# Attention with expert routing on one core: the routing's products and marks move from VectorE to POOL

### What is the reference?

```python
x = x + xattn(layernorm(x), ctx_1024, ctx_1024, mask, Wq, Wk, Wv, Wo, 16)
xt = layernorm(x).reshape(-1, D)
scores = jax.nn.sigmoid(xt @ gate_w.T)
biased = scores + gate_b
_, idx = lax.top_k(biased, 4)
w = jnp.take_along_axis(scores, idx, axis=-1)
w = w / jnp.sum(w, axis=-1, keepdims=True) * 2.5
comb = jnp.zeros((T, 16)).at[jnp.arange(T)[:, None], idx].add(w)
y = sum(comb[:, e:e+1] * (silu_and_mul(xt @ w13[e].T) @ w2[e].T) for e in range(16))
x = x + y + silu_and_mul(xt @ w13_s.T) @ w2_s.T
```

### What was edited?

In all sets but the last, and for the places of the two early groups, POOL computes what VectorE computed: the halves and the mask of the chosen experts, the product of choices and scores, and the product of choices and positions. VectorE keeps the comparison that makes the choices, and the sums of the products. The sum of a product stays in the step in which it was; the pieces of POOL stand at the end of its step, and two semaphores pass the one product buffer back and forth. The scatter's earliest start is counted one step later.

```diff
@@ -191,7 +191,8 @@
         self.s_exp, self.s_mask = sem("exp"), sem("mask")
         self.s_weight, self.s_ended, self.s_slot = sem("weight"), sem("ended"), sem("slot")
         self.s_chain = sem("chain")
-        self.chained = 0
+        self.s_onehot, self.s_prod, self.s_reduced = sem("onehot"), sem("prod"), sem("reduced")
+        self.chained = self.made = self.summed = 0
 
     def chain(self, ins):
         self.chained += 1
@@ -241,9 +242,15 @@
         elif k == 7:
             self.chain(dve.tensor_copy(self.topf[:, :, :], self.topi[:, :, 0:TOPK]))
         elif k == 8:
-            self.chain(dve.tensor_tensor(
+            marks = dve.tensor_tensor(
                 onehot, self.shared.iota[:, :].unsqueeze(1).unsqueeze(1).broadcast_to([P, SET_TILES, TOPK, N_EXPERTS]),
-                self.topf[:, :, :].unsqueeze(3).broadcast_to([P, SET_TILES, TOPK, N_EXPERTS]), ALU.is_equal))
+                self.topf[:, :, :].unsqueeze(3).broadcast_to([P, SET_TILES, TOPK, N_EXPERTS]), ALU.is_equal)
+            if s < SETS - 1:
+                marks.then_inc(self.s_onehot, 1)
+            else:
+                self.chain(marks)
+        elif s < SETS - 1:
+            self.weigh(dve, s, k - 7)
         elif k == 9:
             self.chain(dve.tensor_tensor(self.halves[:, :, :, :], onehot[:, :, 0:2, :], onehot[:, :, 2:4, :], ALU.add))
         elif k == 10:
@@ -254,14 +261,59 @@
                                          sc[:, :, :].unsqueeze(2).broadcast_to([P, SET_TILES, TOPK, N_EXPERTS]), ALU.mult))
             self.chain_here(dve)
             self.chain(dve.reduce_sum(self.taken[:, :, :], self.prod[:, :, :, :], AXX))
-        elif k == 12:
+        else:
+            self.weigh(dve, s, k - 12 + self.WEIGH_STEP)
+
+    WEIGH_STEP, CHOICE_STEPS = 5, 15
+
+    def weigh(self, dve, s, k):
+        if k < self.WEIGH_STEP - 1:
+            return
+        if k == self.WEIGH_STEP - 1:
+            self.reduce_product(dve, self.taken[:, :, :], self.prod[:, :, :, :])
+        elif k == self.WEIGH_STEP:
             self.chain(dve.reduce_sum(self.wsum[:, :], self.taken[:, :, :], AXX))
-        elif k == 13:
+        elif k == self.WEIGH_STEP + 1:
             self.chain(dve.reciprocal(self.wrec[:, :], self.wsum[:, :]))
         else:
             dve.scalar_tensor_tensor(self.shared.weight[:, SET_TILES * s:SET_TILES * (s + 1), :], self.taken[:, :, :], ROUTE_SCALE,
                                      self.wrec[:, :].unsqueeze(2).broadcast_to([P, SET_TILES, TOPK]), ALU.mult,
                                      ALU.mult).then_inc(self.s_weight, 1)
+
+    def reduce_product(self, dve, out, prod):
+        self.summed += 1
+        dve.wait_ge(self.s_prod, self.summed)
+        dve.reduce_sum(out, prod, AXX).then_inc(self.s_reduced, 1)
+        dve.wait_ge(self.s_reduced, self.summed)
+
+    def product(self, pool, out, left, right):
+        if self.made:
+            pool.wait_ge(self.s_reduced, self.made)
+        self.made += 1
+        pool.tensor_tensor(out, left, right, ALU.mult).then_inc(self.s_prod, 1)
+
+    def mark(self, pool, own, s, k):
+        at = slice(self.region(SET_TILES * s), self.region(SET_TILES * s) + SET_TILES)
+        onehot = self.onehot[:, at, :, :]
+        if k == 9:
+            pool.wait_ge(self.s_onehot, s + 1)
+            own(pool.tensor_tensor(self.halves[:, :, :, :], onehot[:, :, 0:2, :], onehot[:, :, 2:4, :], ALU.add))
+            pool.tensor_tensor(self.mask[:, at, :], self.halves[:, :, 0, :], self.halves[:, :, 1, :], ALU.add).then_inc(self.s_mask, 1)
+        elif k == 10:
+            self.product(pool, self.prod[:, :, :, :], onehot,
+                         self.sc[s % 2][:, :, :].unsqueeze(2).broadcast_to([P, SET_TILES, TOPK, N_EXPERTS]))
+
+    def mark_places(self, pool, g, k):
+        piece = k - self.PLACE_STEPS
+        if not 0 <= piece < self.pieces(g):
+            return
+        if piece == 0:
+            pool.wait_ge(self.s_ended, g + 1)
+        first = piece * SET_TILES
+        end = min(first + SET_TILES, self.tiles(g))
+        at = REGION_START[g]
+        self.product(pool, self.prod[:, 0:end - first, :, :], self.onehot[:, at + first:at + end, :, :],
+                     self.pos[:, first:end, :].unsqueeze(2).broadcast_to([P, end - first, TOPK, N_EXPERTS]))
 
     def ranks(self, pe, g, ps):
         n, at = self.tiles(g), REGION_START[g]
@@ -312,13 +364,17 @@
             self.chain(dve.tensor_tensor(self.before[:, :], ends[:, :], self.need[:, :], ALU.subtract))
             self.chain(dve.tensor_scalar(self.done[:, :], ends[:, :], self.shared.tile_at[:, 0:1], None, ALU.is_le))
         elif k == 6:
+            self.chain(dve.tensor_tensor(self.pos[:, 0:n, :], self.pos[:, 0:n, :],
+                                         self.before[:, :].unsqueeze(1).broadcast_to([P, n, N_EXPERTS]), ALU.add))
+        elif k == 7:
             self.chain(dve.reduce_sum(self.passed[:, :], self.done[:, :], AXX))
             self.chain_here(dve)
             dve.tensor_scalar(self.shared.ended[:, g:g + 1], self.passed[:, :], float(N_EXPERTS - 1), None, ALU.min).then_inc(
                 self.s_ended, 1)
-        elif k == 7:
-            self.chain(dve.tensor_tensor(self.pos[:, 0:n, :], self.pos[:, 0:n, :],
-                                         self.before[:, :].unsqueeze(1).broadcast_to([P, n, N_EXPERTS]), ALU.add))
+        elif g < EARLY_GROUPS:
+            first = (k - self.PLACE_STEPS) * SET_TILES
+            end = min(first + SET_TILES, n)
+            self.reduce_product(dve, self.places[:, first:end, :], self.prod[:, 0:end - first, :, :])
         else:
             first = (k - self.PLACE_STEPS) * SET_TILES
             end = min(first + SET_TILES, n)
@@ -397,7 +453,7 @@
     scatter_at, step = {}, 0.0
     for b in range(GROUP_START[EARLY_GROUPS]):
         g = sum(b >= start for start in GROUP_START[1:GROUPS])
-        step = max(step, RANKS_AT[g] + 1 + router.place_steps(g))
+        step = max(step, RANKS_AT[g] + 2 + router.place_steps(g))
         if step + SCATTER_STEPS * BATCH_TILES * TOPK >= G:
             break
         for n in range(BATCH_TILES * TOPK):
@@ -713,8 +769,14 @@
 
         @block.gpsimd
         def _(pool):
-            pool.memset(mhalf[:, :], -0.5).then_inc(s_const, 1)
-            pool.wait_ge(s_const, 1)
+            owned = [0]
+
+            def own(ins):
+                owned[0] += 1
+                ins.then_inc(s_own, 1)
+                pool.wait_ge(s_own, owned[0])
+
+            own(pool.memset(mhalf[:, :], -0.5))
             for i in range(2):
                 for a in range(2):
                     pool.memset(f32(qk_st[i][half(1 - a), a, K_LO, :]), 0.0).then_inc(s_qkz, 1)
@@ -771,6 +833,12 @@
                 pool.indirect_dma_start(
                     out=shared.sorted_rows[g], out_offset=bass.IndirectOffsetOnAxis(ap=shared.slot[:, b * NT + t, j:j + 1], axis=0),
                     in_=sv.tile(b)[:, t, :], in_offset=None).then_inc(shared.s_scat[g][b % 2], DMA)
+
+            def route(g):
+                for s, at in enumerate(SET_FROM):
+                    router.mark(pool, own, s, g - at - 1)
+                for c in range(EARLY_GROUPS):
+                    router.mark_places(pool, c, g - RANKS_AT[c] - 1)
 
             inverse_std(0)
             split_context(0)
@@ -799,10 +867,13 @@
                     inverse_std2(b - 1)
                 if h == XN2_STEP and 0 <= b - 1 < EARLY:
                     apply_norm2(b - 1)
+                route(g)
                 if g in scatter_at:
                     scatter(*scatter_at[g])
             for pair in range((G - SUM_LAG) // 2, G // 2):
                 att_lo(pair)
+            for g in steps[G:]:
+                route(g)
 
         @block.tensor
         def _(pe):
@@ -1175,13 +1246,16 @@
                         dve.tensor_tensor(shared.sw13[1][:, :, at], source[:, :, :], f32(shared.sw13[0][:, :, at]), ALU.subtract)
                     dve.tensor_tensor(shared.sw2[1], c_in.tiles[1][:, 0, :], f32(shared.sw2[0]), ALU.subtract).then_inc(shared.s_swlo, 1)
                 for t, start in enumerate(SET_FROM):
-                    if start < g <= start + router.SET_STEPS:
+                    if start < g <= start + router.CHOICE_STEPS:
                         router.choose(dve, t, g - start - 1)
                 for c in range(EARLY_GROUPS):
-                    if RANKS_AT[c] < g <= RANKS_AT[c] + router.place_steps(c):
-                        if g == RANKS_AT[c] + 1:
-                            dve.wait_ge(s_pjfree, number[("rk", c)] + 1)
-                        router.place(dve, c, g - RANKS_AT[c] - 1)
+                    k = g - RANKS_AT[c] - 1
+                    if k == 0:
+                        dve.wait_ge(s_pjfree, number[("rk", c)] + 1)
+                    if 0 <= k < router.PLACE_STEPS:
+                        router.place(dve, c, k)
+                    elif router.PLACE_STEPS < k <= router.place_steps(c):
```

(3 more changed lines are left out.)

### Where does the old version spend its time?

How to read it: one execution, slowest core, us unless ns; L and a number is a source line. 1 busy time by engine, 2 the same in 40 slices (tenths; PEclk the granted TensorE clock), 3 DMA queues, 4 the chain that set the end, 5 groups by cost and what they waited for, 6 DMA issues and landing times. The chain is left out here.

```text
span 2124.1 us, 57976 instructions
## 1 busy us (share of the span) xinstructions
PE 2048.7 (96%) x16512; PEld 1990.0 (94%) x16512; DVE 1867.6 (88%) x6129; ACT 1684.1 (79%) x4795; POOL 1403.2 (66%) x2094
## 2 busy tenths in 40 slices
PE   6999999999999999999999999999979999999995
PEld 6999999999999999899999999899979999999994
DVE  7999999999999999999999999999887555888898
ACT  6988898888888888888888888888876666666642
POOL 4555555555555555687788887788755664777776
PEclk9999999999999999999999999999999999999997
DMA  7777777777777776786666666666668997999998
GB/s 204 193 182 181 186 190 181 174 192 181 181 181 186 186 187 166 184 209 175 181 177 172 175 179 163 164 174 177 167 207 277 304 307 252 340 341 343 335 373 281
DMA packets 262128, 457.32 MB, mean 215 GB/s; under 512 B 36544, under 2 KB 148672, under 8 KB 261824
## 3 DMA queue, kind: packets, MB, share of 16 engines
q1 hardware_dynamic: 237248, 386.48, 65.1%
q0 software_dynamic: 24576, 67.14, 9.8%
HBM read 141.00 MB, written 144.70 MB: 135 GB/s over the span
## 5 line engine op out<-in xcount | busy, mean ns | idle before, releaser
L792 POOL TENSOR_SCALAR E<-E,rinv 128x256 f32<-128x256 f32 x1024 | 479.6, 479 | 472.2 <-DVE rinv L1105 467.9
L980 ACT ACTIVATE E<-E,negmax 128x256 f32<-128x256 f32 x1024 | 508.7, 502 | 6.2 <-DVE negmax L1130 6.2
L1130 DVE CUSTOM_DVE_ANT_0 E<-pS,m_in 128x256 f32<-128x256 f32 x1024 | 387.6, 416 | 34.2 <-PE pS L889 32.2
L1149 DVE TENSOR_TENSOR PT_lo<-pT,PT_hi 128x512 fp32r<-128x512 f32 x512 | 350.8, 685 | 27.8 <-ACT PT_hi L998 23.5
L1602 POOL DMA_INDIRECT block<-expert_rows,slot x256 | 249.8, 976 | 99.9 <-issue 72.5
L998 ACT ACTIVATE PT_hi<-pT 128x512 fp32r<-128x512 f32 x512 | 304.8, 595 | 9.4 <-PE pT L899 0.2
L899 PE MATMUL pT<-ident,E 128*128 128x128 f32 x2048 | 306.6, 272 | 0.5 <-POOL E L792 0.5
L912 PE MATMUL pV<-PT_hi,V 128*128 128x256 f32 x1024 | 287.2, 303 | 6.4 <-DVE PT_lo L1149 6.4
L964 ACT ACTIVATE qk_sp<-pj 128x256 fp32r<-128x256 f32 x512 | 196.9, 385 | 109.4 <-PE pj L87 101.2
L888 PE MATMUL pS<-qk_st 128*128 128x256 f32 x1024 | 269.2, 284 | 11.4 <-DMA qk_st<-qk_sp 11.3
L889 PE MATMUL pS<-qk_st,qk_sp 128*128 128x256 f32 x1024 | 266.4, 282 | 0.0
(11 more groups left out here) (265 smaller groups left out, 6844.3 us busy)
## 6 DMA issues: line engine op xcount, KB each, us to landing
qk_st<-qk_sp SPq DMA_DIRECT2D x512, 192.0 KB
qk_st<-qk_sp SPq DMA_DIRECT2D x512, 128.0 KB
sorted_rows<-qk_st SPq DMA_DIRECT2D x152, 256.0 KB, 3.6
xg<-sorted_rows SPq DMA_DIRECT2D x76, 512.0 KB, 5.3
expert_rows<-block SPq DMA_DIRECT2D x76, 512.0 KB
acc<-x_plus_attention SPq DMA_DIRECT2D x35, 256.0 KB, 5.9
x_in<-in_x SPq DMA_DIRECT2D x32, 256.0 KB, 3.2
c_in<-in_ctxT SPq DMA_DIRECT2D x32, 256.0 KB, 3.9
```

What stands on the lines that cost most here:

```text
L792: last = pool.tensor_scalar(e[:, t, :], e[:, t, :], rinv[:, r, t:t + 1], 1.0, ALU.mult, ALU.mult)
L980: last = act.activation(E[r][:, t, :], E[r][:, t, :], ACT.Exp, bias=negmax[:, r, t:t + 1], scale=-1.0, accum_out=rowsum[:, r, t:t + 1])
L1130: last = dve.tensor_tensor_reduce(out=E[r][:, t, :], in0=pS[g % 2][:, t, :], in1=m_in.tile(b)[:, t, :], scale=-1.0, scalar=BIG, op0=ALU.ad ...
L1149: dve.tensor_tensor(lo[:, :, :], pT[n % 2][:, :, :], f32(hi[:, :, :]), ALU.subtract).then_inc(s_ptlo, 1)
```

### How long did it take before?

| | before |
|---|---|
| median of three runs | 2125.4 us |
| profiled execution's own time | 2125.91 us |
| span of the profile | 2124.1 us |
| PE busy | 2048.7 us (96%) |
| VectorE (DVE) busy | 1867.6 us (88%) |
| ScalarE (ACT) busy | 1684.1 us (79%) |
| POOL busy | 1403.2 us (66%) |
| POOL, 40 slices | `4555555555555555687788887788755664777776` |
| granted TensorE clock, whole span | 0.992 |

### Did it help?

Slower: a run takes 0.69% more time than it did.

| | before | after |
|---|---|---|
| median | 2124.97 us (2120.2 to 2128.07, 10 runs) | 2138.83 us (2134.31 to 2143.6, 9 runs) |
| ratio | 1 | 1.0069, 95% interval 1.0055 to 1.0082 |
| profiled execution, span | 2124.1 us | 2139.3 us |
| VectorE busy | 1867.6 us | 1843.7 us |
| POOL busy | 1403.2 us | 1430.1 us |

The kernel became slower: by the ratio 0.69%, by the two medians 13.9 us or 0.65%. VectorE really did lose work, 23.9 us of busy time, and POOL took on 26.9 us.

A forecast was written before the change was run, and what follows sets the result against it. The prediction took TensorE to bound the kernel where the change acts, with VectorE following a step or so behind. Its terms summed as 2125 + 6 + 10 + 3 - 5 = 2139 us; it predicted 2138 us, range 2123 to 2152.

The forecast's parts named there:

- A set without scatters: Attention, step of a set's sum: sum on VectorE starts 0.8 us later behind POOL's split and product; TensorE pays in full.
- the 6 us for seven such sets: Sets before POOL issues scatters: seven sets, each with its sum 0.8 us later, lose 6 us.
- The seven sets among scatters: From step 286 on, POOL runs late: sum 2.2 us later, 1.4 of it reaching TensorE, in 7 sets: 10 us lost.
- The term of 3 us for the places: Places begin on the same kind of step; their 12 sums each wait for POOL: 3 us lost.
- the 5 us that lighter steps give back: Lighter steps elsewhere and one fewer wait give back about 5 us.
- the rival forecast: Distance between TensorE and VectorE absorbs late sums, projection waits vanish: 2117 us; chance of faster by over 0.2%: 0.15.

### Why was the prediction right in its sum, and where its terms missed?

**The main cause, as forecast.** With the change the kernel went from 2124.97 to 2138.83 us (2138 was forecast). The cause is that VectorE, which works through its steps in order, waits for a product that POOL makes only after it has split the next context. VectorE stood idle for 30.1 us ahead of 15 sums, and TensorE's wait for the low part of the next projection grew from 11.3 to 21.8 us. With the same instructions and POOL's product put ahead of the split, the kernel took 2118.3 us; with the sum taken one step later, 2120.3 us; with this one product back on VectorE, 2123.2 us (the kernel before took 2126.0 us beside these three). POOL's 26.9 us of added work cost nothing that can be seen once nobody waited for it.

**A set without scatters, forecast 0.8 us: 0.3 in most of them.** The prediction let the sum start 1.1 us after the end of POOL's split, and read from one set that it had started 0.3 us after it before. With the change it started 0.74 us after it in each of them, so it was 0.42 us later and not 0.8: POOL's product took 0.68 us, less than the 0.92 us of the row that stood for it. In the set at 415 us TensorE did wait 0.87 us longer (0.32 to 1.19), but there POOL had also stood 0.42 us waiting for the load of the context. Only one other of the first seven sets had a wait of that size. So the 6 us for seven such sets were too much: TensorE's wait in their steps rose by 3.5 us (2.2 to 5.7), and the kernel fell back by 3.5 us in them, measured at TensorE's products with V.

**The seven sets among scatters, forecast 10 us.** TensorE's wait in these steps rose by 6.3 us (2.3 to 8.6), and the kernel fell back by 7.3 us in them. So here too the term was too large. The loss of a set went with a scatter just ahead of POOL's normalizing: the first set lost 1.9 us, the four other sets with one 1.2 to 1.3 us each, the two without one 0.2 us each.

**The term of 3 us for the places, and the 5 us that lighter steps give back.** With the products of places back on VectorE the kernel took 2140.9 us, a ratio of 1.0063 to before beside the change's 1.0069, so the places' net share is not to be told from zero. Only 6 of their 12 sums waited at all, and each of the 12 steps was spared a product of 0.4 us or more. Outside the steps of the 14 sets, places included, the changed kernel gained 0.7 us by the end of attention, where 5 less 3 had been forecast. That the gain would come in other steps was the wrong part. Most of it lies in the sets' own steps, where the wait takes it away. Where the sums hardly wait, with POOL's product ahead of the split, it shows: by the end of attention that kernel had gained 10.1 us, 6.6 of them in the steps of the 14 sets (0.6 to 0.7 us in most) and 3.2 around the places. It is 7.7 us faster than before between the medians, 0.45% by the ratio. That is near the 2117 us of the rival forecast, in which only the lighter VectorE is felt; with the change as it was made this did not come about.

**A loss that the prediction did not name.** The 15th set is routed at the end of attention. There POOL's marks and product stand behind the last low part of the attention, for which POOL waits 2.33 us, and VectorE waits 2.76 us for the product:

```profile
1578.42 0.42 DVE L286 TENSOR_REDUCE r_taken<-r_prod 128x16 f32<-128x256 f32 x1 [2.76 <-POOL r_prod L293]
...
1579.55 0.38 PE L85 MATMUL pj<-wo_hi,att_hi 128*128 128x256 f32 x1 [1.17 <-DVE x_in L1149]
```

TensorE's wait of 1.17 us, for a row of VectorE behind that sum, is not in the kernel before. From the end of attention to the first matmul of the experts the changed kernel lost 2.1 us more. The kernel with the product ahead of the split has the same two waits and lost 2.3 us there; the one with the product back on VectorE has neither and lost 0.5. The kernel with the sum a step later has the first wait and lost 3.7 us there, so its cure does not reach the last set.

**Luck.** The direction, the wait and its cause were right. That 2138 is so near to 2138.8 is luck: by the end of attention the terms came to 14 us (6 + 10 + 3 - 5, which gives 2139 us) and the trace has 10.1 (3.5 + 7.3 - 0.7), and what was missing was made up at places with no term, 2.1 us at the last set and 3.0 us in the expert phase (these are the parts of the 15.2 us between the two traces). The last of them remains open. From the first matmul of the experts to the end the changed kernel took 551.8 us and the one before 548.9, with 30.8 us of idle TensorE and a granted clock of 0.98 in both. The four other changed kernels took 549.8 to 551.3 us there, also those that are faster as a whole, and there is one trace of the kernel before, so this may be no effect of the change.

### What carries over to other kernels?

Before a piece of a loaded engine's work is moved to an idle one, look at what stands ahead of it in the other engine's order of work at that very time, not at that engine's busy share: POOL was busy for 66% of the span, and VectorE still waited 2.0 us for the product in the mean, because 1.9 us of unrelated work stood ahead of it. The result of a moved piece should be used one step later, or the piece put ahead of the long work of its step; here either turned 14 us of loss into 6 to 8 us of gain. A wait that VectorE takes for side work delays the main work that its program has behind it, which here is the projection that TensorE needs next. And one set is not all sets: the one that was read lost 0.87 us, five of the first seven lost 0.3 to 0.4.

### What did the runs show of the hardware that had not been expected?

The prediction counted the product on VectorE at 1.02 us, the mean of its rows, and more than half of that was waiting. The timelines of VectorE and POOL before the change, at three sets:

```profile
222.96 1.13 DVE L253 TENSOR_TENSOR r_prod<-r_onehot,r_sc 128x256 f32<-128x256 bf16 x1
222.52 1.28 POOL L736 TENSOR_TENSOR cT_lo<-c_in,cT_hi 128x512 fp32r<-128x512 f32 x1
...
899.59 0.39 DVE L253 TENSOR_TENSOR r_prod<-r_onehot,r_sc 128x256 f32<-128x256 bf16 x1
...
1565.47 0.42 DVE L253 TENSOR_TENSOR r_prod<-r_onehot,r_sc 128x256 f32<-128x256 bf16 x1
```

In the 13 sets where POOL's subtraction (the second half of the context split) had begun first, VectorE's product, with both inputs in SBUF, took 1.12 to 1.26 us and ended 0.28 or 0.29 us after the subtraction. Where POOL stood idle it took 0.41 or 0.42 us. In the one set where both began together, at 899.59 us, the product took 0.39 us, and POOL's subtraction took 1.55 us in place of 1.29. So the sum was already tied to the end of POOL's context split before the change, without a semaphore, and the trace books that waiting as busy time. This is why the hand-over, at 0.74 us behind the split, made the sum only 0.42 us later than it had been.

That the two hold each other up agrees with the Trainium skill, "SBUF — State Buffer", section "Who interferes with whom": a VectorE instruction with two SBUF inputs contends with a GpSimd instruction that reads SBUF.

Without that waiting the product is 0.39 to 0.42 us on VectorE and 0.68 us on POOL, 1.6 to 1.7 times as long, and the first mark 0.25 and 0.43 us. The Trainium skill, "GPSIMD Engine Reference", section "4.1 Engine selection", has about twice as slow for operations with two inputs; at these sizes the runs show somewhat less.
